# The second third of the first image is asked for on ScalarE's DMA queue in place of SyncE's

### What is the reference?

```python
x = x + _L0_conv_ref(_gn(x), ...)
x = x + _L1_conv_ref(_gn(x), weights_real, weights_imag)

# _L0_conv_ref
pooled = x.mean(axis=(-2, -1))
gate = softmax(pooled @ gate_w.T + gate_b)
kw1 = einsum('be,eoihw->boihw', gate, experts_w1) + conv1_w     # 7 experts, 3x3
kb1 = gate @ experts_b1 + conv1_b                               # the same for kw2, kb2
out1 = relu(per_sample_conv(x, kw1, kb1))
out2 = per_sample_conv(out1, kw2, kb2)
return identity + out2

# _L1_conv_ref: 33x33 lowest Fourier modes, mixed over the channels, and back
X = einsum('bcnm,in,jm->bcij', x, Px_f, Pt_f)
out_kept = einsum('bcij,coij->boij', X, weights_real + 1j * weights_imag)
return real(einsum('boij,in,jm->bonm', out_kept, Px_i, Pt_i))
```

### Which lines change?

The issue of the second part of image 0 leaves SyncE's program and becomes the first instruction of ScalarE's. Its size, its destination and its semaphore stay as they are.

```diff
@@ -278,6 +278,8 @@
         def _(sp):
             def load_x(s):
                 for h in range(XCH):
+                    if s == 0 and h == 1:
+                        continue
                     sp.dma_start(xin[:, s, XP[h]:XP[h + 1]], x[s, :, XP[h]:XP[h + 1]]).then_inc(x_ld[s][h], 16)
 
             def load_consts(n):
@@ -554,6 +556,7 @@
                 nc.scalar.copy(out_copies[:, n].rearrange("n (s o m) -> n s o m", s=S, o=2),
                                ps.rearrange("n (o s m) -> n s o m", o=2, s=S)).then_inc(out_copy, 1)
 
+            act.dma_start(xin[:, 0, XP[1]:XP[2]], x[0, :, XP[1]:XP[2]]).then_inc(x_ld[0][1], 16)
             act.wait_ge(zeroed, CLEARED)
             nc.scalar.activation(unread[:], stat[:, 0:1], ACT.Exp)
             weight_squares()
```

### Where does the old version spend its time?

The page is one execution under the profiler, slowest core; times in us unless marked ns, Lnnn a source line. Parts: engine busy times, 40 slices in busy tenths (PEclk is TensorE's granted clock), DMA queues, the critical chain, the costliest instruction groups (busy, mean ns, idle before and its releaser), DMA issues.

```text
span 124.1 us, 3737 instructions; the slowest of 8 cores (122.5 to 124.1 us)
## 1 busy us (share of the span) xinstructions
PE 110.5 (89%) x1552; PEld 64.0 (52%) x1552; DVE 87.7 (71%) x218; ACT 65.1 (52%) x112; POOL 31.8 (26%) x45
## 2 busy tenths in 40 slices
PE   6998699699999999899999998999769979999920
PEld 2334454245535554455554557689649955463400
DVE  4375299998994999999795957997684973336160
ACT  4002894996678750691989521694691631334400
POOL 7001004454244070074376330710000000001700
PEclk9999999999999999999999999999999989999997
DMA  2999999999999960077000018991760000015496
GB/s 58 254 261 271 312 333 319 317 337 334 328 313 327 316 239 20 3 186 200 0 0 0 5 28 184 291 247 27 188 192 5 5 5 0 5 45 151 104 283 183
DMA packets 15200, 20.71 MB, mean 167 GB/s; under 512 B 7248, under 2 KB 11856, under 8 KB 15184
## 3 DMA queue, kind: packets, MB, share of 16 engines
q1 hardware_dynamic: 15184, 20.48, 56.0%
HBM read 15.76 MB, written 4.72 MB: 165 GB/s over the span
## 4 chain that ended last, share of the span: by engine, by line
PE 59%; DVE 15%; DMA 7%; ACT 6%; issue 5%; SPq 3%; POOL 1%; DVEq 1%; ACTq 0%
PE bank L1008 20%; PE bank L1168 8%; DMA wx<-in_weights 7%; PE bank L1146 7%; PE bank L992 6%; PE bank L1207 5%; PE bank L1080 3%; PE bank L1088 3%; ACT u L524 3%; DVE bst L786 2%; DVE xin L777 2%; PE bank L1064 2%; DVE g_room L707 2%; ACT t_hl L501 2%; PE bank L1009 1%
## 5 line engine op out<-in xcount | busy, mean ns | idle before, releaser
L1008 PE MATMUL bank<-g_room,kern 128*64 128x480 f16 x90 | 20.5, 369 | 1.6 <-DVE g_room L707 0.9
L1009 PE MATMUL bank<-g_room,kern 128*64 128x480 f16 (+1 forms) x90 | 19.9, 362 | 0.0
L1008 PE MATMUL bank<-o_room,kern 128*64 128x480 f16 (+1 forms) x90 | 19.3, 361 | 0.0
L1009 PE MATMUL bank<-o_room,kern 128*64 128x480 f16 (+1 forms) x90 | 19.3, 361 | 0.0
L358 POOL TENSOR_TENSOR o_room<-o_room 128x480 f16<-128x480 f32 (+3 forms) x16 | 12.8, 800 | 19.4 <-ACT o_room L477 18.8
L1008 PEld LDWEIGHTS bank<-g_room,kern 128*64 128x64 f16 x90 | 8.9, 109 | 9.8 <-issue 4.5
L992 PE MATMUL bank<-cst 128*128 128x512 f16 x53 | 13.8, 380 | 0.0
L865 DVE TENSOR_TENSOR o_room<-bank,o_room 96x384 f32<-96x384 f32 x13 | 6.6, 548 | 9.9 <-PE bank L1207 9.9
L1008 PEld LDWEIGHTS bank<-o_room,kern 128*64 128x64 f16 x90 | 9.1, 109 | 8.3 <-issue 2.2
L475 ACT ACTIVATE o_room<-bank,kb,wsc 128x480 f32<-128x480 f32 (+2 forms) x12 | 7.9, 676 | 7.7 <-PE bank L1009 7.5
L997 PE MATMUL bank<-t_hl 96*128 96x512 f16 x37 | 10.8, 459 | 1.2 <-DVE t_hl L868 1.2
(11 more groups left out here) (130 smaller groups left out, 206.9 us busy)
## 6 DMA issues: line engine op xcount, KB each, us to landing
corn<-in_corners SPq DMA_DIRECT2D x16, 544.0 KB, 17.5
xin<-in_x SPq DMA_DIRECT2D x6, 384.0 KB, 8.0
x_scratch<-xin SPq DMA_DIRECT2D x8, 288.0 KB, 5.2
o_room<-x_scratch SPq DMA_DIRECT2D x16, 144.0 KB, 3.2
out<-o_room SPq DMA_DIRECT2D x2, 576.0 KB, 4.3
out<-o_room SPq DMA_DIRECT2D x4, 288.0 KB, 3.6
wx<-in_weights SPq DMA_DIRECT2D x2, 288.0 KB, 8.7
corn<-in_corners SPq DMA_DIRECT2D x2, 272.0 KB, 18.2
```

The source lines that it names most:

```text
L1008: nc.tensor.matmul(ps[0:64, 0:ng[0] * W], left[:, wp, d, :], lo[:, gp, a:a + ng[0], d:d + W], **edge)
L1009: ins = nc.tensor.matmul(ps[64:128, 0:ng[1] * W], right[:, wp, d, :], hi[:, gp, a:a + ng[1], d:d + W], **edge)
```

### How fast was the old version?

| | before |
|---|---|
| median of 3 runs | 125.81 us (125.16 to 125.86) |
| profiled execution, its own time | 126.04 us |
| its span, slowest core | 124.1 us |
| spans of the eight cores | 122.5 to 124.1 us |
| granted TensorE clock, mean of a core | 0.984 to 0.997 |
| busy: TensorE / VectorE / ScalarE / GpSimd | 89% / 71% / 52% / 26% |
| moved by DMA on the slowest core | 20.71 MB |
| a part of an image, median from issue to landing | 8.0 us |
| a weight tensor, the same | 8.7 us |

### Did it help?

Change in run time: +1.1%.

The changed kernel took 127.44 us (median of 15 executions, 125.89 to 129.65) against 125.39 us for the kernel before (15 executions, 124.8 to 126.86). The ratio is 1.0114, with a 95% interval of 1.0084 to 1.0144: slower by 1.1%, where 0.2% faster was forecast. The ratios here leave out executions with one die far behind the other and those over 1.5% above the quickest of the same kernel, of the changed kernel seven of 15, so they are nearer to 1 than the medians, which differ by 1.6%.

The account below looks back on a forecast made before the run. The prediction took the late landing of the second weight tensor, followed by ScalarE's squares, to bound the kernel where the change acts. It took 0.3 us off the chain: 125.81 - 0.3 = 125.5 us, range 124.8 to 126.1 us.

Parts of the forecast that it names:

- Image 0 is not on the chain: Start of the kernel: image 0's last statistics and the gate's maximum could slip about 0.6 us free, behind ScalarE's squares.
- The rival: DMA engines at the start: image parts share them, first and third land later, weights 0.5 us later, 126.3 us; no own chance.
- ScalarE pays the issue in idle time: ScalarE's start: the new issue costs about 0.45 us within a stretch idle for 8.76 us, so no cost.
- SyncE's issues start 0.45 us early: SyncE's queue: one of three issues leaves, so all later ones, the weights among them, start 0.45 us earlier.
- a hole in the traffic is filled for 0.3 us: DMA traffic between 5 and 6 us, share only 0.67: a second queue may fill it, winning about 0.3 us.
- Nothing behind it in TensorE's work gives it back: TensorE's work behind the start: the 0.3 us taken off the chain stays won in full.

### Why was the prediction wrong?

The main cause: the first part of image 0 no longer has the DMA engines to itself. Its statistics started at 6.0 to 7.8 us in place of 4.0 to 4.8 us (5.9 to 8.6 us in a second profile), the latest core's gate came later, and on some cores TensorE's clock halved after the longer wait, which added 1.7 us. The latest are the cores that got the smaller rate between 2 and 4 us, one of each pair of neighbours, 174 to 203 GB/s in place of 246 to 290 GB/s: in both profiles the four latest gates are theirs. With the second part asked for only at 2.8 us or later, in two other kernels, the first statistics were back at 4.0 to 4.9 us, but the second part then landed at 10 us and later, so neither undid the change cleanly (ratios 1.0435 and 1.0751). With only half of the second part on the second queue the loss was smaller, 1.0028 (0.999 to 1.0065).

**"Image 0 is not on the chain; its statistics may slip by 0.6 us at no cost."** This step failed, twice. The slack was that of one core, the slowest, whose weights came late (13.08 us); there it was even more than 0.6 us, as ScalarE's exponentials, which use the maximum, started only at 14.71 us. On four of the other cores of the very same profile ScalarE was waiting for the gate's maximum, by 0.18 to 0.73 us: they had no slack at all. And the slip reached the latest core: the six statistics ended at up to 10.7 us, against 9.6 us before, and the latest maximum started at 14.75 us against 13.68 us.

**"The rival: the parts share the engines, and the weights are served later; 126.3 us."** The sharing was named, but hung on the wrong load and under-priced. ScalarE's squares of the second weights started in the median core at 12.6 and 12.7 us in the two profiles of the changed kernel, and at 11.9, 12.4 and 12.6 us in three profiles of kernels with one queue (the kernel before, the same with more scratch products, the same with its statistics held back), so at most part of that lateness is the second queue's. The first part was later by 2 to 3 us. The Trainium skill, "DMA: Bandwidth & Descriptors", section "Queues, rings and completion order", says that every DMA engine takes turns between the queues that have work for it. For two loads asked for together the traces agree: taking the statistics of the second part first, they could start no earlier (6.1 to 8.1 us), so both parts came late together. For a load asked for later they do not, and the measurement decides: with an even share of the 250 to 290 GB/s that a core moved, its 0.39 MB would need about 3 us by my estimate, but asked for at 2.8 us it landed 7 to 9 us later.

**"ScalarE pays the issue in idle time; SyncE's issues start 0.45 us early; a hole in the traffic is filled for 0.3 us."** The first held (0.39 us, and ScalarE waited over 7 us for the weights afterwards). The second came to 0.07 us from one slowest core to the other, and core by core to between 0.42 us earlier and 0.31 us later, as some of the next issues took longer. The hole at 5 us was filled and another opened at 6 us. The term of 0.3 us was not there: the squares of the second weights started in the median core at 12.6 us, against 11.9 us before.

**"Nothing behind it in TensorE's work gives it back."** The term put at nothing was TensorE's clock: TensorE added to the loss. With the changed kernel profiled in a typical execution, the slowest core idled 0.99 us before the third part landed and 1.51 us before the product of the statistics, its granted clock fell from 1.00 to 0.50, that is from 2.4 to 1.2 GHz, and twelve scratch products ahead of the gate (their results are not used) took 4.44 us in place of 2.75 us. Filling the wait with five more scratch products brought the ratio from 1.0114 and 1.0116 (two measurements) down to 1.0051 (1.0021 to 1.0082), while the same filler in the kernel before gave 1.0000 (0.9976 to 1.0024). So about 0.6 of the 1.1% went through the clock. What is left, 0.5% or 0.6 us, is of the size of the later gate of the latest core, 15.95 us against 15.50 us in the first pair of profiles; that part is by the traces, and no run isolated it. Holding the statistics of the kernel before back until the second part had landed, on one queue, gave 1.0028 (0.9986 to 1.0069), too wide to price it. The Trainium skill, "TensorE: Matmul & The Clock Gate", section "What's actually happening", tells of these two levels, the lower one after idle time; the rows of this core agree.

**The metric.** Most of the loss is in the slowest core of eight, which I had not priced. In the second measurement, with both kernels on one chip, the median core's span was 123.8 us against 123.4 us for the kernel before, while the times compared differ by 1.2%, about 1.5 us. The slowest core had a mean clock of 0.981 to 0.986 in 11 of 12 compared executions of the changed kernel, 0.986 or less in 15 of 58 of the kernel before, and none under 0.987 in 11 with the wait filled. Five of the changed kernel's 21 executions took 129.25 to 129.65 us, each with a core at a mean clock of 0.947 to 0.953.

### What carries over to other kernels?

A second queue moved no more here: summed over the eight cores, 1331 to 1419 GB/s in the first 8 us in five profiles with two queues from the start, 1316 to 1413 GB/s in three with one. At a start that is bound by transfers it took from the load that is used first, so keep that load alone at the head, and count what lands, not what is issued. Read a slack on all cores, not on the slowest one alone, since the next core may already wait for what you are about to delay. Where scratch work fills a wait of TensorE, look at its granted clock after any change that lengthens the wait, and try a longer filler.

### What did the runs show of the hardware?

With two loads asked for at 0.73 us on two queues, exactly one core of each pair of neighbours (0 and 1, 2 and 3, 4 and 5, 6 and 7) moved only 166 to 203 GB/s between 2 and 4 us, the other 263 to 298 GB/s, in all five profiles of such kernels; in three profiles with one queue all cores moved 246 to 290 GB/s. The eight together moved 1817 to 1905 GB/s there, against 2130 to 2141 GB/s with one queue, and made up for it by 8 us. The four latest gates were those of the four slower cores in all five. Which core of a pair lost changed from one profile to the next. The Trainium skill, "HBM Reference", section "Specifications (TRN2)", says that the two cores of a pair share the bandwidth of their memory. That the uneven rates go by pairs fits it, but no run here shows that the memory is what they contend for, and why one core takes the larger share is open.

A load asked for on the idle second queue is not served ahead: asked for at 2.8 us it landed at 10.0 to 11.7 us, and asked for at 4.6 us, behind the landing of the first part, at 12.2 to 14.7 us, against 6 to 8 us when asked for at 0.73 us.

How long TensorE idled did not by itself tell whether its clock fell. In the second profile of the changed kernel core 1 idled 0.99 and 1.51 us in its last two waits ahead of the statistics' product and lost its clock, and core 2 with 1.82 and 0.45 us did too; core 5 with 0.97 and 1.33 us and core 7 with 0.51 and 1.52 us kept theirs. In the first profile of the changed kernel no core's clock fell ahead of the gate. Its compared executions, of both measurements, go from 125.89 to 127.92 us.
